# First spline block spread by TensorE with a matrix of zeros and ones, and a new order of two groups of sums

**Profiler page.** The page is one execution under the profiler, slowest core; times in us unless marked ns, Lnnn a source line. Parts: engine busy times, 40 slices in busy tenths (PEclk is TensorE's granted clock), DMA queues, the critical chain, the costliest instruction groups (busy, mean ns, idle before and its releaser), DMA issues.

```text
span 833.0 us, 20697 instructions; the slowest of 8 cores (816.9 to 833.0 us)
## 1 busy us (share of the span) xinstructions
PE 641.6 (77%) x8775; PEld 424.8 (51%) x8775; DVE 530.4 (64%) x1077; ACT 284.5 (34%) x474; POOL 286.7 (34%) x323
## 2 busy tenths in 40 slices
PE   9998999888665676647576666566899989889867
PEld 5876877765433444324343333244245344457766
DVE  4987978768735575556655485536889698753314
ACT  3554545623101111011111011013758576753211
POOL 6899885599999000000000000006312224110000
PEclk9999999999868878878988578869899999999978
DMA  8999999696999999999999999727474326453444
GB/s 272 326 340 328 334 334 296 206 320 223 299 310 349 341 340 341 349 337 327 347 347 338 339 346 338 270 80 210 120 203 102 103 54 175 134 153 91 116 147 161
DMA packets 49591, 211.29 MB, mean 254 GB/s; under 512 B 16744, under 2 KB 29640, under 8 KB 36060
## 3 DMA queue, kind: packets, MB, share of 16 engines
q1 hardware_dynamic: 42422, 200.49, 73.7%
q0 software_dynamic: 2592, 6.38, 2.8%
q10 hardware_dynamic: 4486, 3.11, 1.2%
HBM read 183.22 MB, written 9.44 MB: 231 GB/s over the span
## 4 chain that ended last, share of the span: by engine, by line
DMA 36%; PE 29%; DVE 7%; SPq 5%; issue 3%; ACT 1%; ACTq 0%; DVEq 0%; POOL 0%; POOLq 0%
DMA L_w<-in_L_conv_w 27%; DMA O_four<-in_L_conv_w 6%; PE B_pm L941 6%; PE C_pu L1977 5%; PE C_pf L1984 4%; PE L_pd L324 2%; SPq L778 2%; PE C_pa L1886 2%; PE C_pb L1941 1%; DVE C_wk L1741 1%; PE C_pb L2007 1%; PE C_pa L1926 1%; DMA mixed<-C_xt 1%; DVE O_four L1741 1%; PE C_pa L2047 1%
## 5 line engine op out<-in xcount | busy, mean ns | idle before, releaser
L844 DVE TENSOR_TENSOR B_cross<-B_pm,L_diag 128x1024 f32<-128x1024 f32 x63 | 77.1, 1224 | 124.7 <-PE B_pm L941 123.3
L725 POOL DMA_DIRECT2D K_im<-K_y_last x2 | 1.4, 676 | 273.4 <-ACT K_y_last L808 273.4
L941 PE MATMUL B_pm<-L_w,B_sz 128*32 128x256 f32 x608 | 54.0, 515 | 37.9 <-DMA L_w<-in_L_conv_w 35.0
L849 DVE TENSOR_REDUCE B_r<-B_cross 128x128 f32<-128x1024 f32 x63 | 76.9, 1220 | 2.2
L941 PE MATMUL B_pm<-L_w,L_shared 128*32 128x256 f32 x608 | 49.9, 485 | 35.9 <-DMA L_w<-in_L_conv_w 35.0
L614 PE MATMUL A_ph<-A_fh,L_once 128*64 128x68 f32 x1664 | 65.4, 228 | 7.6 <-issue 6.0
L614 PEld LDWEIGHTS A_ph<-A_fh,L_once 128*64 128x64 f32 x1664 | 60.0, 140 | 17.0 <-issue 7.9
L1977 PE MATMUL C_pu<-C_square,K_cb 128*32 128x512 f32 x384 | 55.4, 641 | 13.8 <-DVE C_ub L1754 11.2
L1594 ACT ACTIVATE C_square<-C_wk,K_shut 128x2048 f32<-128x2048 f32 x32 | 63.2, 1996 | 7.4 <-DVE C_wk L1741 7.4
L808 ACT ACTIVATE B_sz<-L_pd 32x256 f32<-32x256 f32 x64 | 24.0, 374 | 113.5 <-PE L_pd L324 112.2
L434 ACT ACTIVATE L_shared<-A_ph 128x340 f32<-128x340 f32 (+1 forms) x96 | 46.6, 485 | 42.8 <-PE A_ph L614 27.4
(11 more groups left out here) (230 smaller groups left out, 1265.5 us busy)
## 6 DMA issues: line engine op xcount, KB each, us to landing
L_w<-in_L_conv_w SPq DMA_DIRECT2D x34, 2048.0 KB, 27.7
O_four<-in_L_conv_w SPq DMA_DIRECT2D x22, 2048.0 KB, 27.5
L_once<-in_x SPq DMA_DIRECT2D x12, 1024.0 KB, 16.9
O_four<-in_x SPq DMA_DIRECT2D x10, 1024.0 KB, 18.2
L_w<-in_x SPq DMA_DIRECT2D x10, 1024.0 KB, 18.1
L_w<-in_L_conv_w SPq DMA_DIRECT2D x12, 512.0 KB, 18.9
C_copies<-C_xt SPq DMA_DIRECT2D x40, 128.0 KB, 4.2
O_four<-in_L_conv_w SPq DMA_DIRECT2D x8, 512.0 KB, 12.8
```

Of the source, the lines that this page charges most:

```text
L844: dve.tensor_tensor(cross[:], P_m[u % 2][:, :].rearrange("p (n b) -> p n b", b=8), l0.diag[:].unsqueeze(1).broadcast_to([128, 128, 8]), AL ...
L849: dve.tensor_reduce(R[t % 2][:, 2 * half:2 * half + 2].rearrange("p k s o -> p (k s o)"), cross[:], AX_X, ALU.add).then_inc(s_r, 1)
L941: ins = pe.matmul(P_m[u % 2][kg * 32:kg * 32 + 32, at:at + 256], SZ[kw % 2][:, 2 * half + k2, hh * 4 + kg, 2 * s:2 * s + 2] .rearrange("p ...
```

**Starting point.**

| | us |
|---|---|
| median of three runs | 836.39 |
| lowest and highest | 835.02, 836.54 |
| profiled execution, its own time | 834.82 |
| its span in the trace, slowest core (5) | 833.0 |
| spans of the eight cores | 816.9 to 833.0 |
| TensorE busy | 641.6 |
| VectorE busy | 530.4 |
| ScalarE busy | 284.5 |
| GpSimd busy | 286.7 |

**Reference program.**

```python
x = x + _L0_conv_ref(_gn(x), ...)
x = x + _L1_conv_ref(_gn(x), L1_conv_grid, L1_conv_W)   # spline: bases of x over 12 knots, weighted per channel
x = x + _L2_conv_ref(_gn(x), L2_conv_W, L2_conv_b)
x = x + _L3_conv_ref(_gn(x), L3_conv_W)

def _L1_conv_ref(x, grid, W):
    bases = _spline_bases(x, grid, SPLINE_ORDER)
    return jnp.einsum('...ck,ck->...c', bases, W)
```

**Change tried.** Ahead of the last phase a table `spread` is filled: each 32 rows hold the identity of 32 four times side by side. When the first pair's rows are scaled, TensorE multiplies the first 512 columns of each band with it, the four bands into two ring banks, PU and PF, and ScalarE copies the four banks into `TT`. The 16 transfers of the first block are gone; the second block's are split eight to eight over two queues. In all pairs, the sums into PF of a block's second tile are written behind the sums into PU of its third tile.

```diff
--- before.py
+++ after.py
@@ -1007,6 +1007,7 @@
         self.dc = pl.sb("dc", [128, 128])
         self.CA, self.CB = pl.sb("ca", [128, KG, C]), pl.sb("cb", [128, KG, C])
         self.f0, self.slope0 = pl.sb("f0", [128, 1]), pl.sb("slope0", [128, 1])
+        self.spread = pl.sb("spread", [128, 128])
         self.y_last, self.y_out = pl.sb("y_last", [128, 2, 4, 4, C]), pl.sem("y_out")
 
         self.coef = tmp.sb("coef", [128, KNOTS])
@@ -1150,6 +1151,8 @@
         mid = self.gk[:, MID:MID + 1]
         for k in range(4):
             rows, knots = slice(k * C, k * C + C), slice(k * self.KG, (k + 1) * self.KG)
+            self.link(dve, dve.tensor_copy(self.spread[rows].rearrange("q (k c) -> q k c", k=4),
+                                           self.ident[rows, rows].unsqueeze(1).broadcast_to([C, 4, C])))
             self.link(dve, dve.tensor_scalar(self.rel[rows], self.gk[rows, knots], mid[rows], None, ALU.subtract))
             self.link(dve, dve.tensor_scalar(self.far[rows], self.rel[rows], -1.0 if k < 2 else 1.0, None, ALU.mult))
             for g in range(self.KG):
@@ -1219,7 +1222,8 @@
         s_dv1, s_dd1, s_sv1, s_pv1 = pl.sem("dv1s"), pl.sem("dd1s"), pl.sem("sv1s"), pl.sem("pv1s")
         s_ve1, s_rs1, s_tn = pl.sem("ve1s"), pl.sem("rs1s"), pl.sem("tns")
         s_dev1, s_middle, s_lines = pl.sem("dev1s"), pl.sem("middles"), pl.sem("lines")
-        first_in, first_pool = [[pl.sem(f"{name}{b}") for b in range(4)] for name in ("first_in", "first_pool")]
+        first_in, first_pool = [{b: pl.sem(f"{name}{b}") for b in (1, 2, 3)} for name in ("first_in", "first_pool")]
+        s_spread, s_kept0 = pl.sem("spreads"), pl.sem("kept0")
         sp_in, pool_in = [pl.sem(f"sp_in{h}") for h in range(2)], [pl.sem(f"pool_in{h}") for h in range(2)]
         s_w, s_q = pl.sem("ws"), pl.sem("qs")
         s_sum, s_sumu, s_ub = pl.sem("sums"), pl.sem("sums_u"), pl.sem("ubs")
@@ -1271,7 +1275,7 @@
 
         assert OP == 4
 
-        TAKEN = [("back0", 0, 2), ("turn", 0, 4), ("back0", 1, 2), ("turn", 1, 4)]
+        TAKEN = [("back0", 0, 2), ("turn", 0, 4), ("back0", 1, 2), ("spread", 0, 2), ("turn", 1, 4)]
         for i in range(OP):
             if not end(i):
                 TAKEN.append(("back0", i + 2, 2))
@@ -1301,6 +1305,7 @@
 
         TILES = 4 * KG
         ON_SP = 10
+        FIRST_ON_SP = {1: 8, 2: ON_SP, 3: ON_SP}
 
 
         BLOCKS = [("x1", 0), ("x1", 1), ("x1", 2), ("x3", 0), ("x1", 3), ("x3", 1), ("x3", 2), ("x3", 3)]
@@ -1330,9 +1335,14 @@
 
         def copied(eng, i, b):
 
-            if i == 0:
-                eng.wait_ge(first_in[b], 16 * (11 if b == 0 else ON_SP))
-                eng.wait_ge(first_pool[b], 16 * (5 if b == 0 else 16 - ON_SP))
+            if i == 0 and b == 0:
+                for l in range(2):
+                    k, before, use = bank_of("spread", 0, l)
+                    eng.wait_ge(free[k], before + 1)
+                eng.wait_ge(s_kept0, 2)
+            elif i == 0:
+                eng.wait_ge(first_in[b], 16 * FIRST_ON_SP[b])
+                eng.wait_ge(first_pool[b], 16 * (16 - FIRST_ON_SP[b]))
             elif b % 2 == 0:
                 eng.wait_ge(sp_in[b // 2], 16 * ON_SP * i)
                 eng.wait_ge(pool_in[b // 2], 16 * (16 - ON_SP) * i)
@@ -1462,8 +1472,8 @@
             load_images(sp, 1, (0, 1))
             load(2)
             sp.wait_ge(s_tn, 2)
-            for b in range(4):
-                copies(sp, 0, 0, 6 if b == 0 else ON_SP, b * 512, 512, first_in[b])
+            for b in (1, 2, 3):
+                copies(sp, 0, 0, FIRST_ON_SP[b], b * 512, 512, first_in[b])
             replicate(1, 0)
             load(3)
             replicate(1, 1)
@@ -1534,8 +1544,8 @@
 
             channel_root(0)
             pool.wait_ge(s_tn, 2)
-            for b in range(4):
-                copies(pool, 0, 11 if b == 0 else ON_SP, 16, b * 512, 512, first_pool[b])
+            for b in (1, 2, 3):
+                copies(pool, 0, FIRST_ON_SP[b], 16, b * 512, 512, first_pool[b])
             for i in range(OP):
                 if not last(i):
                     channel_root(i + 1)
@@ -1569,6 +1579,16 @@
                         act.wait_ge(s_t, 4 * (i - 2))
                         act.wait_ge(s_sg, 2 * i - 4)
                     act.activation(XT[i % 3][:, b * 512:b * 512 + 512], PB[k][:, :], ACT.Copy).then_inc(free[k], 1)
+
+            def spread_kept():
+
+                for l in range(2):
+                    k, before, use = bank_of("spread", 0, l)
+                    act.wait_ge(ring, use)
+                    act.activation(TT[:, l, 0:512], PB[k][:, :], ACT.Copy).then_inc(free[k], 1)
+                for l, bank in enumerate((PU, PF)):
+                    act.wait_ge(s_spread, l + 1)
+                    act.activation(TT[:, 2 + l, 0:512], bank[:, :], ACT.Copy).then_inc(s_kept0, 1)
 
             def rows3(i, parts):
 
@@ -1620,8 +1640,7 @@
             rows_back(0)
             turned(0, (0, 1, 2, 3))
             rows_back(1)
-            act.wait_ge(s_tn, 2)
-            copies(act, 0, 6, 11, 0, 512, first_in[0])
+            spread_kept()
             turned(1, (0, 1, 2, 3))
             for i in range(OP):
                 for n in range(TILES):
@@ -1900,6 +1919,19 @@
                         ins = pe.transpose(PB[k][:, n * 128:n * 128 + 128], X[i % 2][:, at:at + 128], ident[:, :])
                     ins.then_inc(ring, 1)
 
+            def spread_first():
+
+                pe.wait_ge(s_tn, 2)
+                for w4 in range(4):
+                    bank, done = ((PU, PF)[w4 - 2], s_spread)
+                    if w4 < 2:
+                        k, before, use = bank_of("spread", 0, w4)
+                        pe.wait_ge(free[k], before)
+                        bank, done = PB[k], ring
+                    rows = slice(w4 * C, w4 * C + C)
+                    pe.matmul(bank[:, :], keep.spread[rows, :], XT[0][rows, 0:512], start=True, stop=True,
+                              tile_position=(w4 * C, 0)).then_inc(done, 1)
+
             def mean1_tensor(i):
 
                 pe.wait_ge(s_ms1, i + 1)
@@ -1967,7 +1999,7 @@
                                     start=(n == 0), stop=False, is_transpose=True, skip_group_check=True)
                 ins.then_inc(s_t, 1)
 
-            def add_up(i, n):
+            def add_u(i, n):
 
                 b, g = n // KG, n % KG
                 squared(pe, i, n)
@@ -1978,6 +2010,10 @@
                                     start=(g == 0), stop=(g == KG - 1), tile_position=(0, w4 * C))
                 if g == KG - 1:
                     ins.then_inc(s_sumu, 1)
+
+            def add_f(i, n):
+
+                b, g = n // KG, n % KG
                 if g == 0 and (n > 0 or not first(i)):
                     pe.wait_ge(s_x2, 8 * i + 2 * b)
                 for w4 in range(4):
@@ -2054,12 +2090,17 @@
             back0(1)
             mean1_tensor(0)
             variance1_tensor(0)
-            back0_w(1, (0, 1, 2, 3))
+            back0_w(1, (0, 1, 2))
+            spread_first()
+            back0_w(1, (3,))
             turn(1, (0, 1, 2, 3))
             back0(2)
             for i in range(OP):
                 for n in range(TILES):
-                    add_up(i, n)
+                    add_u(i, n)
+                    if n % KG != 1:
+                        for m in ([n] if n % KG == 0 else [n - 1, n]):
+                            add_f(i, m)
                     if n == 0 and not first(i):
                         mean2_tensor(i - 1)
                     if n == 0 and not end(i) and not first(i):
```

**Predicted.** The end was taken to hang on the first block's hand-over and later TensorE's spline sums. Terms 2.6 + 0.9 + 0.9 = 4.4 us off 836.4 gave 832.0, taken as 832.3 us, range 829.0 to 836.0.

**Effect.** Run time went down by 0.75%.

| | before | after |
|---|---|---|
| median, us | 836.18 | 829.66 |
| lowest to highest, us (4 runs each) | 835.02 to 836.54 | 826.65 to 830.36 |
| ratio, 95% interval | 1 | 0.9925, 0.9899 to 0.9952 |
| span of the slowest core in the trace | 833.0 | 827.8 |
| mean of the eight cores' spans | 826.9 | 824.7 |

The kernel became faster by 6.5 us, 0.8%. That is the slowest core; the mean core of this one profiled execution became faster by 2.2 us only. The readings that the argument rests on are therefore also given as means over the eight cores. In some executions, whatever the kernel, the cores of one die show a lower granted clock and the time is some per cent longer; all medians and ratios of this document leave these executions out.

What follows compares the result with a forecast made beforehand.

Steps and rivals of the forecast that it cites:

- What bounded the kernel: First block's hand-over: the first clamp waits for the last landing, VectorE idle 4.4 us; it moves from 576.98 to about 572.6.
- The four row tiles run side by side: First block's spread: four 512-column matmuls overlap as the four column tiles do, about 0.86 us at the fast clock.
- ScalarE takes less over: First square: the second pair's turned rows leave ScalarE only at 575.78, so it moves there from 578.36, by 2.6 us.
- 2.6 us are carried on: From the first square onward: the 2.6 us gained there are counted in full to the kernel's end.
- The order is worth 0.9 us by six blocks and 0.9 us by one early mean: Spline sums: 0.15 us in each of six blocks by covering VectorE's 0.8; mean's matmul one 0.86 us group earlier, once.
- Behind it comes mostly TensorE in order, so the gain reaches the end: Behind the first block's hand-over: mostly TensorE working in order, so 2.6 us is carried to the end.
- The total: Whole kernel: 4.4 us off 836.4 gives 832.0, taken as 832.3; faster 0.73, the same 0.18, slower 0.09.
- The clock, the strongest rival: Last phase: much of the gain is TensorE's clock staying high with shorter idle gaps; from the experiments, no chance given.

**Why the prediction was right where it was, and its size was not.**

All distances here are means over the eight cores of one traced execution, counted from the end of VectorE's scaling of the first pair; "the third pair's mean" is the VectorE row that reads the mean of the third pair's norm, and "the end" the last sum of output rows. The change has two parts: the spread (the first block's 16 transfers replaced by four matmuls with a matrix of zeros and ones and four copies) and the order (in every block of three tiles the second tile's sums into the bank PF written behind the third tile's sums into PU).

**What bounded the kernel.** The step was: the first clamp waits 4.4 us for the last landing, then VectorE's own work sets it. Right. The first clamp moved from 8.65 to 4.09 us behind the end of the scaling, by 4.56 us; 4.4 was forecast. (The prediction speaks of eleven transfers from three queues; it is sixteen from three, of which eleven stood on the two queues that also carry the later blocks.)

**The four row tiles run side by side.** Right: four matmuls of 512 columns in four groups of 32 rows began within 0.02 us of each other and were done in 1.13 us at the full clock. The Trainium skill, "TensorEngine Tiling (Array Packing)", section Key Properties, says that different tiles can execute weight loads and matmuls in parallel; this trace agrees, by that 1.13 us.

**ScalarE takes less over.** The step was that the first square waits for the second pair's turned rows and gains 2.6 us. Right over the cores: it moved from 10.03 to 7.64 us in the first trace of the full change and to 7.27 in the second, by 2.4 and 2.8 us.

**2.6 us are carried on.** A size that was a little small: with the spread alone the second pair's mean came 3.0 and 2.8 us earlier and the third's 3.5 and 3.0, in its two traces. The path was another one, too. The spline's first sums, which before waited for the first square in every core, no longer wait for it; TensorE's own turning of the second pair's rows now ends last. They began 2.4 and 2.1 us earlier (9.72 and 9.97 against 12.09 us). From there to the second pair's mean it took 4.00 us in both traces against 4.66 before, of which three cores with the slow clock, at 5.3 to 5.7 us against 4.17 in the five others, make 0.5; these 0.7 us the prediction did not have.

**The order is worth 0.9 us by six blocks and 0.9 us by one early mean.** The sum was right, 1.8 against 1.9 and 1.7 measured with the order alone; the terms were not. The early mean counted more than once: 0.5 and 0.3 us at the second pair's mean, another 1.4 up to the third's, where VectorE's wait for TensorE ahead of the mean fell from 1.5 to 0.7 us. The later blocks gave nothing there: from the third pair's mean to the fourth's the kernel before took 47.85 us and the order alone 47.87 and 47.87, though TensorE's waits in it fell from 3.1 to 2.5 us a core. What took their place is not shown.

**Behind it comes mostly TensorE in order, so the gain reaches the end.** This step failed, and it would have made the forecast smaller, not larger. The full change was 5.05 and 5.45 us ahead of before at the third pair's mean, more than the 4.4 of the sum, and 5.9 and 6.1 at the third pair's signs, but 4.3 and 5.2 at the fourth pair's signs, and 3.9 and 5.1 at the end. In the fourth pair 1.6 and 0.9 us are given back, where TensorE's pauses grew from 2.16 to 3.45 and 2.99 us a core (it stands there without a semaphore to wait for, until a packet of instructions has landed; the last section has this). With the spread alone the lead went from 3.5 to 2.6 us at the end in one trace, and from 3.0 us to 0.9 behind in the other.

**The total.** 4.1 us were forecast and 6.5 measured, 0.9925 (0.9899 to 0.9952), and 0.9928 in the second series of runs. The direction and the range held, the range by 0.7 us; the size was too small by over a third. The mean core's path in the two traces gave 3.9 and 5.1 us, about the forecast, but as a larger start and a loss behind it, so that this agreement is in part luck. In the second series, where there are enough executions to say so, the mean core's span became 5.2 us shorter, plus or minus 1.5, and the slowest core stood as far above it as before (5.6 and 6.0 us). So most of the gain in time is the mean core's and not chance in the slowest one. Of the 6.5 us of the first series some can still be chance: the mean core began its last phase 1.7 us later in the first trace of the full change than in that of before, and 2.3 earlier in the second, with the difference there already ahead of the changed work.

**The main cause of the outcome.** It is the removal of two waits in the last phase. The first block's hand-over no longer waits for transfers (first clamp 4.56 us earlier, of which 3.0 to 3.5 us are left at the third pair's mean with the spread alone), and the new order releases the next pairs' statistics earlier (1.7 to 1.9 us there with the order alone). Together they measure 5.05 and 5.45 us at that point; the two parts alone add up to 5.4 and 4.7 us there (3.48 and 1.93, 2.99 and 1.69). The clock, the strongest rival, was tested: filling matmuls without a use in the old kernel held the granted clock at 1.00 from 580 to 610 us in all cores, where it had been 0.72 to 0.89 in the first 12 us of it, and the third pair's mean came 0.43 us earlier, or 1.09 if counted from that execution's first clamp; the time was 1.0003 (0.9984 to 1.0021) of before. The Trainium skill, "TensorE: Matmul & The Clock Gate", section What's actually happening, says that the default is the throttled clock and that activity releases it. The trace agrees, by that change of the granted clock; the released clock was worth 0.4 to 1.1 us, a side matter beside 5.

**What stays open.** Measured by the kernel's time, the order alone brought 4.0 and 2.2 us (0.9952 and 0.9974) and the spread alone nothing that can be measured (1.0004 and 0.9986), but both together 6. The mean core's span says the same: 1.6 and 2.4 us shorter with the order, 0.1 longer and 0.4 shorter with the spread, 5.2 shorter with both. The traces show the spread's 3 us and show them partly or wholly lost later when it stands alone. Why they are lost less beside the order was not settled. In the series that had all three, the intervals allow the sum of the parts (0.9956 against 0.9928); all runs together put the sum at 0.9960 and the whole at 0.9927, apart by about the interval of that difference (0.003).

**What to carry to other kernels.**

Where a first hand-over waits on small transfers that only copy rows between partition groups, a matmul with zeros and ones and a copy from PSUM can take their place, and the hand-over's gain ends where the receiving engine's next own work begins: look that row up, it gives the number. When several waits on one chain are shortened, follow them to a row late in the kernel, over all cores, before adding them to the time: the spread alone was 3 us ahead in the third of four pairs and, in one trace, behind at the end. A low clock in the rows costs only where the matmuls that it stretches are waited for: holding it up here brought 0.4 to 1.1 us. And where an engine stands still without a semaphore to wait for, count its instructions up to the pause and look for a packet of the instruction queue that ends just before it: a few instructions added far ahead can move such a pause onto other work.

**What the runs showed of the hardware.**

Four matmuls of 512 columns, each with 32 rows and all 128 output partitions, in the four row groups and into four banks, took 1.13 us from the first start to the last end. That is near the 1.04 to 1.07 us that the rows give for four column tiles into one bank (0.86 us where they follow one another), and far from four such times in a row.

TensorE stood still for up to 4.7 us at a time (in the first trace of the spread alone) amid matmuls that waited for no semaphore. In all 64 cores traced (eight executions of eight cores) the first of these pauses of the fourth pair stands ahead of the 6966th or 6967th matmul row of the trace, and the second, where there is one of half a us or more (33 cores), 128 on; so the first fell within the mixing matmuls before, within a group into PF in the kernels with the spread, and within a group into PU in the filled kernel. All 97 ended 1.2 to 1.7 us after a packet of 16 KB on the queue named "instruction" had landed. The pauses differ between cores in length (from the third pair's signs to the fourth's, 1.4 to 3.4 us a core in the kernel before, 2.0 to 4.7 us in the first trace of the spread alone), and can be longer than what a change gains.

Two executions of one kernel differ by up to 4 us in when the mean core begins the last phase (565.48 and 561.45 us), so one profile a kernel can't tell a gain of 2 us by its span. A short distance between two rows within the phase can: to the third pair's mean, some 50 us on, they agreed within 0.5 us in each of the three kernels traced twice. To the last rows' sum, some 255 us on, they differed by up to 3.5 us (254.73 and 258.25).
